# A megakernel of four transformer blocks: head rotation of its third attention split into single vector instructions among the units, group transposes of its second attention moved to DMA

**Trace summary.** One profiled execution on the slowest core, in us unless ns is written; L12 is line 12 of the kernel. 1 busy time (PEld: TensorE's weight loads), 2 busy tenths in 40 slices (PEclk: granted clock), 3 DMA queues, 4 the chain that ended last, 5 costly groups with the idle time before them and its releaser, 6 DMA issues.

```text
span 1334.5 us, 30516 instructions
## 1 busy us (share of the span) xinstructions
PE 1067.7 (80%) x11431; PEld 706.6 (53%) x11431; DVE 1070.0 (80%) x2450; ACT 755.0 (57%) x1410; POOL 723.7 (54%) x799
## 2 busy tenths in 40 slices
PE   5840599990599999559998639989889899986998
PEld 2520499970333333437886516656666655653555
DVE  7889577757899999587896699999998576669784
ACT  4436433330499999324442449999999433325432
POOL 5797677757101230023343269989988647771461
PEclk9975799995755555768999855555555799997999
DMA  9952355543099999327783249999998211110000
GB/s 357 403 236 86 92 126 130 130 139 95 4 200 192 191 194 200 83 68 179 207 207 103 56 94 163 164 157 171 167 167 145 73 45 59 48 49 24 24 25 32
DMA packets 397826, 176.30 MB, mean 132 GB/s; under 512 B 360817, under 2 KB 379505, under 8 KB 395249
## 3 DMA queue, kind: packets, MB, share of 16 engines
q1 hardware_dynamic: 391584, 158.78, 51.9%
q0 software_dynamic: 4800, 13.11, 3.2%
q10 hardware_dynamic: 1296, 2.48, 0.6%
HBM read 63.04 MB, written 22.81 MB: 64 GB/s over the span
## 4 chain that ended last, share of the span: by engine, by line
PE 38%; DVE 21%; ACT 13%; issue 13%; POOL 8%; DMA 6%; ACTq 0%; SPq 0%; POOLq 0%; DVEq 0%
PE s_all L1096 24%; PE bank L1096 4%; ACT arena L1962 4%; POOL ffbuf L868 2%; ACT arena L1907 2%; PE s_all L1314 2%; PE s_all L1507 2%; PE bank L1314 1%; ACT s_all L1951 1%; DVE xt_lo L2080 1%; DVE stats L2059 1%; POOL c_lo L1001 1%; DVE ffbuf L2424 1%; PE s_all L1103 1%; ACT arena L1759 1%
## 5 line engine op out<-in xcount | busy, mean ns | idle before, releaser
L1096 PE MATMUL s_all<-xt_hi,arena 128*96 128x128 f16 (+2 forms) x1448 | 201.2, 276 | 11.3 <-DVE ffbuf L2424 5.8
L1907 ACT ACTIVATE arena<-s_all,small 128x1024 int16<-128x1024 f32 x128 | 154.0, 1204 | 8.3 <-DVE small L2592 5.4
L1507 PE MATMUL s_all<-arena 32*128 32x512 f16 x256 | 130.1, 610 | 10.4 <-ACT arena L1907 9.2
L1096 PEld LDWEIGHTS s_all<-xt_hi,arena 128*128 128x128 f16 (+1 forms) x1448 | 104.8, 106 | 61.6 <-DVE xt_lo L2080 5.9
L1962 ACT ACTIVATE arena<-ffbuf,small 128x256 f32<-128x256 f32 x256 | 114.4, 496 | 22.4 <-DVE small L2671 22.4
L1103 PE MATMUL s_all<-zeros 128*128 128x512 f16 x124 | 39.4, 480 | 106.0 <-DVE moments L2065 57.7
L788 POOL TENSOR_TENSOR arena<-arena,ws_col 128x768 f16<-128x768 f32 (+1 forms) x36 | 50.3, 1398 | 135.5 <-PE bank L1096 120.8
L893 POOL DMA_INDIRECT arena<-rows,slot_misc x24 | 27.8, 1157 | 173.1 <-DVE slot_misc L2226 161.8
L1573 PE MATMUL s_all<-arena 32*128 32x256 f16 x512 | 86.9, 399 | 35.2 <-DVE small L2671 31.9
L1096 PE MATMUL s_all<-arena 128*96 128x96 f16 (+4 forms) x1260 | 103.7, 248 | 7.4 <-DVE arena L2430 4.4
L1096 PEld LDWEIGHTS s_all<-arena 128*96 128x96 f16 (+4 forms) x1260 | 84.8, 115 | 29.3 <-issue 9.7
(11 more groups left out here) (414 smaller groups left out, 2886.9 us busy)
## 6 DMA issues: line engine op xcount, KB each, us to landing
arena<-in_w_pairs SPq DMA_DIRECT2D x16, 1024.0 KB, 9.8
arena<-in_w_experts SPq DMA_DIRECT2D x48, 320.0 KB, 4.4
arena<-in_w_blocks SPq DMA_DIRECT2D x36, 384.0 KB, 3.1
slots<-zeros SPq DMA_DIRECT2D x1, 8064.0 KB, 32.0
outs<-xn SPq DMA_DIRECT2D x63, 128.0 KB, 2.0
arena<-in_w_attn SPq DMA_DIRECT2D x4, 512.0 KB, 10.1
arena<-arena SPq DMA_TRANSPOSE x91, 3.3
x<-in_x_in SPq DMA_DIRECT2D x2, 512.0 KB, 4.6
```

Of the source, the lines that this page charges most:

```text
L1096: m = nc.tensor.matmul(outp, lhs, rhs, start=(first and n == 0), stop=(last and n == len(steps) - 1), skip_group_check=True)
L1507: m = nc.tensor.matmul(bank[2 * (n % S2_BUFS) + h][:, :], turned2[s][0][r:r + 32, i * P:(i + 1) * P], turned2[s][1][r:r + 32, h * HALF:(h ...
L1907: nc.scalar.activation(p2_pair[j % P2_PAIRS][:, first:first + T].bitcast(I16), s2[n % S2_BUFS], ACT.Exp, bias=small[:, 1, s * L2_UNITS + v ...
```

**Timings so far.**

| what | before |
|---|---|
| median of 3 runs | 1334.95 us (1334.15 to 1339.55) |
| the profiled execution: time, span | 1336.36 us, 1334.5 us |
| PE, DVE, ACT, POOL busy over the span | 80%, 80%, 57%, 54% |
| mean granted TensorE clock | 0.757 |
| shares of the chain that ended last | PE 38%, DVE 21%, ACT 13%, issue 13%, POOL 8%, DMA 6% |

**Computes.**

```python
# layer 2: 16 heads of 16; 512 queries of x times 512 keys of both batches in the tiles of the kernel
q = fq_sym((ln(x) @ Wq + bq) * scale);  k, v = fq_sym of (cond @ Wkv + bkv)      # 8-bit steps
attn = softmax(q @ k.T);  attn = fq_unsigned(attn);  x += gate * ((attn @ v) @ Wp + bp)

# layer 4: 32 heads of 8, rotary positions, a causal and masked part and an adapter part
q = q * cos + rotate_half(q) * sin;  k = k * cos + rotate_half(k) * sin
w = softmax(q @ k.T / sqrt(8) + mask);  o = w @ v
a = tanh(gate) * softmax(q @ a_k.T / sqrt(8));  o = o + a @ a_v
x += gate * (o @ Wo)

# layer 6: amax = max(abs(w_block 128x128)), used to scale weights to fp8
```

**Patch.** In layer 4 the rotation of the keys and queries of heads 8 to 31 becomes six parts (keys and queries of heads 8 to 15, 16 to 23, 24 to 31) of eight instructions each; one instruction (`rotate_step`) follows each of units 0 to 15, and one follows every second unit from 16 to 78. GpSimd's staging waits for the part that it needs. `normalise` takes a buffer of its own for its product, as the old one is in use by the rotation for longer. In layer 2 the keys and queries of groups 1 to 3 are transposed by two DMA transposes a group on SyncE's queue, between the probabilities' transposes, and the transposes on TensorE and copies on ScalarE go away. GpSimd's maximum over all partitions moves from the end of layer 1 to the end of layer 2.

```diff
@@ -316,6 +316,7 @@
         av_w = part("av_w").rearrange("p (t c) -> p t c", t=NT)
         NSPLIT = L4_GROUPS * (HPG - 1)
         ahl = region[:, 2 * R:2 * R + NT * NSPLIT * VC].bitcast(F16).rearrange("p (a t c) -> p a t c", a=2, t=NT)
+        weighted4 = region[:, 2 * R + NT * NSPLIT * VC:2 * R + NT * NSPLIT * VC + D]
         mask_sb = ffbuf[:, 0:2 * T].rearrange("p (b q k) -> p b q k", b=B, q=2)
         masked = ffbuf[:, 2 * T:3 * T].rearrange("p (s h k) -> p s h k", s=2, h=2)
         amax_f = small[:, 7, 8:16].rearrange("p (t h) -> p t h", t=2)
@@ -477,6 +478,7 @@
         a4_c = sem("a4_c")
         a4_ce = sem("a4_ce")
         a4_ready = sem("a4_ready")
+        a4_rot = sem("a4_rot")
         a4_mask = sem("a4_mask")
         a4_gate = sem("a4_gate")
         f6_ctx = sem("f6_ctx")
@@ -543,8 +545,8 @@
 
         G = {}
         for l in ATTN_LAYERS:
-            for name in ("sums", "s", "nb", "exp", "pv", "free", "chain", "ot", "oh", "ol", "y") + \
-                        (("staged", "pool", "tp", "te") if l == 2 else ()):
+            for name in ("sums", "s", "exp", "pv", "free", "ot", "oh", "ol", "y") + \
+                        (("nb", "staged", "pool", "tp", "te") if l == 2 else ("chain",)):
                 G[l, name] = sem(f"g{l}_{name}")
 
         def whole(k):
@@ -637,6 +639,15 @@
             def turn_probabilities2():
 
                 for j in range(L2_ALL // 2):
+                    if j % (L2_UNITS // 2) in (5, 7):
+                        g, n = j // (L2_UNITS // 2) + 1, j % (L2_UNITS // 2) // 2 - 2
+                        if g < L2_GROUPS:
+                            sp.wait_ge(G[2, "staged"], g + 1)
+                            if g > 1:
+                                sp.wait_ge(G[2, "s"], (g - 1) * L2_UNITS)
+                            sp.dma_start(turned2[g % 2][n].rearrange("p (t q) -> p t q", t=NT),
+                                         staging2[n][g % 2].rearrange("p t h c -> p (t h c)"),
+                                         transpose=True).then_inc(G[2, "te"], 16)
                     sp.wait_ge(G[2, "exp"], 2 * j + 2)
                     if j >= P2T_PAIRS:
                         sp.wait_ge(G[2, "pv"], 2 * (j - P2T_PAIRS) + 2)
@@ -1050,8 +1061,8 @@
                     if u % 4 == 2:
                         adapter_maximum(n // 4)
                     if g + 1 < L4_GROUPS:
-                        if g == 1 and u == 2:
-                            pool.wait_ge(a4_ready, 4 + 3)
+                        if g % 2 and g + 1 < L4_GROUPS and u == 2:
+                            pool.wait_ge(a4_rot, 8 * (g + 1))
                         if u in (2, 3):
                             stage_queries(g + 1, u - 2)
                     if n < 2:
@@ -1059,8 +1070,8 @@
                     if n in (4, 5):
                         stage_keys(1, 2, n - 4)
                     if g + 2 < L4_GROUPS:
-                        if n == 8:
-                            pool.wait_ge(a4_ready, 3)
+                        if g % 2 == 0 and u == 8:
+                            pool.wait_ge(a4_rot, 8 * (g + 1))
                         if u in (8, 9):
                             stage_keys(g + 2, 1, u - 8)
                         if u in (12, 13):
@@ -1081,7 +1092,7 @@
                     attention4()
                 if l == 0:
                     pairs1()
-                if l == 1:
+                if l == 2:
                     pool.wait_ge(f6_wmax, 1)
                     nc.gpsimd.partition_all_reduce(cmax[:, 1, :], cmax[:, 0, :], P, RMAX).then_inc(f6_all, 1)
 
@@ -1484,14 +1495,6 @@
                 m.then_inc(a2_vtp, 1)
 
 
-                def turn_group(g, s, n):
-
-                    if n == 0:
-                        pe.wait_ge(G[2, "staged"], g + 1)
-                        pe.wait_ge(G[2, "free"], g)
-                    pe.wait_ge(G[2, "te"], g * 2 + n)
-                    turn_heads(s, n, 6 + g % 2)
-
                 def turn_heads(s, n, b):
                     for i in range(NT):
                         m = nc.tensor.transpose(bank16[b][:, i * P:(i + 1) * P],
@@ -1502,7 +1505,7 @@
                     g, v = n // L2_UNITS, n % L2_UNITS
                     s, r, i = g % 2, 32 * (v // NT), v % NT
                     if v == 0:
-                        pe.wait_ge(G[2, "te"], g * 2 + 2)
+                        pe.wait_ge(G[2, "te"], 2 + 32 * g)
                     for h in range(2):
                         m = nc.tensor.matmul(bank[2 * (n % S2_BUFS) + h][:, :], turned2[s][0][r:r + 32, i * P:(i + 1) * P],
                                              turned2[s][1][r:r + 32, h * HALF:(h + 1) * HALF], start=True, stop=True)
@@ -1540,8 +1543,6 @@
                         scores(n + S2_BUFS)
                     if n >= P2_LAG:
                         values(n - P2_LAG)
-                    if g + 1 < L2_GROUPS and v in (12, 18):
-                        turn_group(g + 1, 1 - g % 2, v // 18)
                 for n in range(L2_ALL - P2_LAG, L2_ALL):
                     values(n)
                 output_projection(2, "l2p")
@@ -1593,7 +1594,7 @@
                     pe.wait_ge(land4[j % HL_PAIRS], stored1(j % HL_PAIRS) + 16 * (j // HL_PAIRS + 1))
                     if n == 0:
                         pe.wait_ge(a4_vst, 1)
-                        pe.wait_ge(a4_ready, 4)
+                        pe.wait_ge(a4_ready, 3)
                     if u % (L4_UNITS // 2) == 0 and g:
                         pe.wait_ge(G[4, "free"], 2 * (g - 1) + half + 1)
                     for h in range(2):
@@ -1887,10 +1888,6 @@
                                              ACT.Copy)
                 m.then_inc(a2_v16, 1)
 
-                def copy_group(g, s, n):
-                    act.wait_ge(G[2, "tp"], g * 2 + (n + 1))
-                    nc.scalar.activation(turned2[s][n], bank16[6 + g % 2], ACT.Copy).then_inc(G[2, "te"], 1)
-
                 act.wait_ge(G[2, "tp"], 1)
                 nc.scalar.activation(turned2[0][1], bank16[6], ACT.Copy).then_inc(G[2, "te"], 1)
                 context4(6, 7)
@@ -1909,8 +1906,6 @@
                                          scale=scale_g[s][:, 0, i, h:h + 1],
                                          accum_out=small[:, 2, s * L2_UNITS + v:s * L2_UNITS + v + 1]
                                          ).then_inc(G[2, "exp"], 1)
-                    if g + 1 < L2_GROUPS and v in (14, 20):
-                        copy_group(g + 1, 1 - s, v // 20)
                 output_projection(2)
 
             def attention4():
@@ -2654,7 +2649,36 @@
                 rotate(kn, 0, first)
                 dve.wait_ge(a4_e, 2)
                 rotate(qn, 0, first)
-                rotate(kn, first, L4_HEADS)
+
+                def rotate_step(m, step):
+
+                    y = (kn, qn)[m % 2]
+                    h0 = first + m // 2 * first
+
+                    def tiles(buf, q):
+                        return buf.rearrange("p (b q) (h d) -> p q b h d", q=2, d=L4_DIM)[:, q][:, :, h0:h0 + first, :]
+
+                    wide = [P, B, first, L4_DIM]
+                    if step < 4:
+                        q, c = step % 2, step // 2 * 4
+                        v, w = tiles(y, q), tiles(tmp, q)
+                        sin = rope[:, 1, q, :].unsqueeze(1).unsqueeze(1).broadcast_to(wide)
+                        if m:
+                            dve.wait_ge(a4_rot, 8 * m)
+                        ins = nc.vector.tensor_tensor(w[:, :, :, c:c + 4], v[:, :, :, 4 - c:8 - c], sin[:, :, :, c:c + 4],
+                                                      ALU.mult)
+                    elif step < 6:
+                        v = tiles(y, step - 4)
+                        cos = rope[:, 0, step - 4, :].unsqueeze(1).unsqueeze(1).broadcast_to(wide)
+                        dve.wait_ge(a4_rot, 8 * m + 4)
+                        ins = nc.vector.tensor_tensor(v, v, cos, ALU.mult)
+                    else:
+                        c = (step - 6) * 4
+                        v, w = [buf.rearrange("p t (h d) -> p t h d", d=L4_DIM)[:, :, h0:h0 + first, c:c + 4]
+                                for buf in (y, tmp)]
+                        dve.wait_ge(a4_rot, 8 * m + 6)
+                        ins = nc.vector.tensor_tensor(v, v, w, ALU.add if c else ALU.subtract)
+                    ins.then_inc(a4_rot, 1)
 
                 def maxima(n):
                     g, u = n // L4_UNITS, n % L4_UNITS
@@ -2684,7 +2708,9 @@
                     tiles = NT // 2
                     o = bank[6 + half][:, 0:2 * tiles * HPG * VC].rearrange("p (t h c) -> p t h c", h=HPG, c=VC)
                     rs = small[:, 3, 32 * half:32 * half + 32].rearrange("p (t h) -> p t h", h=HPG)
-                    t_o = tmp[:, half, :].rearrange("p (t h d) -> p t h d", h=HPG, d=L4_DIM)
+                    t_o = weighted4.rearrange("p (t h d) -> p t h d", h=HPG, d=L4_DIM)
+                    if g or half:
+                        dve.wait_ge(G[4, "free"], 2 * g + half)
```

(6 more changed lines are left out.)

**After the run.** Slower: a run takes 0.9% more time than it did.

The changed kernel took 1348.83 us (median of 6 runs, 1343.78 to 1353.74), the one before 1338.70 us beside it; ratio 1.009, 95% interval 1.0072 to 1.0107 (ratios are estimated from all runs and need not be the quotient of the two medians, which is 1.0076 here). The change made the kernel slower by 0.9%.

A forecast was written before the change was run, and what follows sets the result against it. Layer 2 was taken as bound by TensorE, ScalarE and VectorE running level, layer 4 by a nearly full ScalarE. 1335 less 3 (layer 2) less 4 (layer 4: 10 won, 6 given back) made 1328, placed at 1328.5 us; range 1317 to 1340.

The forecast's parts named there:

- Layer 2, three of 5.2 us forecast: Layer 2: six transposes of 0.87 us leave TensorE, 5.2 us in all, of which 3 us are counted as won.
- what the DMA queue takes back: Layer 2: six added DMA transposes delay probability transposes and ScalarE waits; 3 us of 5.2 us stay won.
- the moved maximum costs nothing: GpSimd's maximum over partitions, moved to layer 2's end, lies off the chain of waits and counts as zero.
- Layer 4's first units, 10 us to win: Layer 4, units 0 to 7: three query rotations cost up to 12.8 us; 2.4 us stay, 10 us can be won.
- the forecast's price: Layer 4: one rotation instruction inside the loop costs VectorE 0.33 to 0.64 us.
- the first unit would hardly start earlier: Layer 4: unit 0's start hardly moves, as its scores wait for staged queries.
- What single instructions give back, 6 us with the first sixteen units: Layer 4: 48 rotation instructions inside the loop give back 0 to 8 us over 64 units; 6 us counted.
- the free time of VectorE: Layer 4: VectorE has 218 of 241 us filled, about 0.19 us free per unit.
- the upper bound: Layer 4: 0.64 us per rotation instruction, from eight that took 5.1 us beside a busy GpSimd.
- The rival that came true: Layer 4: every single rotation waits for GpSimd, 64 units at 2.2 us; with layer 2's stall about 1343 us; slower 0.16.
- a stall of layer 2's DMA queue: Layer 2: the DMA queue with six added transposes stalls; part of the rival's about 1343 us.

**Why the prediction was wrong.**

**Main cause.** The kernel became slower because the single rotation instructions of layer 4, each with two inputs in SBUF (the on-chip memory of the kernel's tiles), met GpSimd's 1.15 us subtractions, which read SBUF too, and waited until they ended. In units 16 to 79, with one rotation instruction to every two units, 28 of the 32 took 1.26 to 1.40 us instead of 0.28 to 0.42 us. VectorE then paced these units at 2.46 us instead of 2.01 us, 28.6 us lost. With nothing changed but the place of the rotation within the unit, two instructions earlier, the kernel took 1333.07 us instead of 1348.83 us (ratio to the kernel before 0.9964 instead of 1.009), and these units 139.9 us instead of 157.2 us. With GpSimd's subtraction cut in two and the rotation left where it was, it took 1328.89 us (0.9957), and these units 133.6 us.

**Layer 2, three of 5.2 us forecast: right, and somewhat low.** The forecast was that taking six transposes from TensorE and six copies from ScalarE, three engines that run level, wins 3 us after what the DMA queue takes back. Layer 2's units went from 181.1 to 176.7 us, 4.4 us, with TensorE 5.0 and ScalarE 5.5 us less busy, although the DMA engines' share rose from 0.98 to 1.01 over these units. With this half alone the kernel took 1329.88 us, ratio 0.9943 (0.9923 to 0.9963). That the moved maximum costs nothing fits this and was not tried apart.

**Layer 4's first units, 10 us to win: nearly right.** Units 0 to 15 went from 43.5 to 35.3 us, 8.2 us: the three blocks of eight rotations behind units 2, 4 and 6 had taken 15.4 us, and the sixteen single instructions in their place took 10.0 us, 0.62 us each, within the forecast's price. That the first unit would hardly start earlier was a small miss: the time from the end of the first rotation of queries to the first maximum fell from 6.6 to 5.0 us. TensorE began the scores 0.7 us sooner, and VectorE took them up 0.4 us after that; before, held by the keys' rotation, it had taken them up 1.3 us after.

**What single instructions give back, 6 us with the first sixteen units: the step that failed.** The forecast priced one instruction at 0.33 us (alone) to 0.64 us (an eighth of a block of eight beside GpSimd) and set that against the free time of VectorE. In units 16 to 79 it cost 1.23 us (39.4 us for 32), nearly twice the upper bound, and these units lost 28.6 us. The free time was smaller as well, 0.13 us a unit (128.7 less 120.5 us over 64 units) and not 0.19 us. The upper bound came from a block, and the rows of that block, VectorE first and then GpSimd, show that it is no bound for one instruction:

```profile
785.58 0.28 DVE L2628 TENSOR_TENSOR arena<-arena,rope 128x128 f32<-128x128 f32 x1
785.78 0.28 DVE L2627 TENSOR_TENSOR arena<-arena,rope 128x128 f32<-128x128 f32 x1
785.98 1.24 DVE L2628 TENSOR_TENSOR arena<-arena,rope 128x128 f32<-128x128 f32 x1
787.26 1.52 DVE L2633 TENSOR_TENSOR arena<-arena,rope 128x256 f32<-128x256 f32 x2
788.81 1.26 DVE L2636 TENSOR_TENSOR arena<-arena 128x256 f32<-128x256 f32 x1
789.99 0.41 DVE L2637 TENSOR_TENSOR arena<-arena 128x256 f32<-128x256 f32 x1
```

```profile
785.91 1.16 POOL L1001 TENSOR_TENSOR arena<-arena 128x512 f16<-128x512 f32 x1 [3.43 <-ACT arena L1970]
...
788.58 1.21 POOL L1001 TENSOR_TENSOR c_hi<-arena,c_hi 128x512 f16<-128x512 f32 x1
```

Two of the eight met one of GpSimd's subtractions of 1.16 and 1.21 us and took 1.24 and 1.26 us, and four took 0.28 to 0.41 us, as alone; of the single ones in units 16 to 79 nearly every one met such a subtraction.

**The rival that came true.** The forecast named a wait of every single rotation behind GpSimd as its strongest way to a slower time, at 2.2 us a unit and 1343 us with a stall of layer 2's DMA queue, and took it for unlikely. The wait came and the stall did not. The price that the forecast gave it was low by its own rows: VectorE was busy for 1.80 us a unit (218.25 us of 241 us at 1.99 us a unit), and one instruction of 1.3 us to two units makes 2.45 us by this estimate. Measured were 2.46 us.

**Why the wait was nearly the whole of GpSimd's instruction each time.** With chance meetings a wait would be half a subtraction in the mean. But the meeting repeats itself. One event, the end of a unit's masking of scores on VectorE, starts both ways: ScalarE's exponentials and cast, with GpSimd's subtraction 0.17 us behind the cast, and VectorE's next steps (a subtraction, the next maximum and masking) up to the rotation. In one instance the masking ended at 842.71 us, the subtraction began at 844.48 us and the rotation at 844.51 us, 1.8 us later both; 28 times the rotation came 0.02 to 0.04 us behind. That the two ways are equally long is a coincidence of this placement. In the first 16 units VectorE was as full (35.2 of 35.2 us), yet only two of 16 instructions took more than 1.2 us; there most of the subtractions that met a rotation began when GpSimd's own instruction before them ended, and not behind ScalarE's cast. This account is read from start times; what the runs show is that the repeated wait goes when the rotation is moved or GpSimd's subtraction is cut in two.

The wait itself is the rule of the Trainium skill, page "SBUF — State Buffer", sections "Who interferes with whom" and "Summary: rules for kernel authors": a VectorE instruction with two SBUF inputs contends with a GpSimd instruction that reads SBUF, and the one that comes second is blocked until the first has finished. The trace agrees: a rotation that started 0.03 us behind a subtraction of 1.15 us took 1.27 us, one that started 0.04 us ahead took 0.28 us, and masking instructions with one SBUF input kept 0.41 us.

**The sum.** Measured in the traces: 4.4 us won in layer 2, 8.2 us in layer 4's first units, 1.3 us behind unit 80, 3.0 us in the stretches ahead of the two layers' units, 0.1 us at the end, and 28.6 us lost: 11.6 us lost in sum, against spans of 1346.0 and 1334.5 us, a ratio that stands for 12 us and medians that lie 10.1 us apart. Why the stretch before layer 2 differs by 2.1 us stays open; runs with the same code there differ by more (with the whole change the first maximum of layer 2 came at 359.44 us, with layer 2's half alone at 366.06 us).

**What to carry to other kernels.**

An instruction of VectorE with two SBUF inputs, put singly into a loop in which GpSimd reads SBUF, is priced at its own time plus the rest of the GpSimd instruction that it may meet (here 0.28 us and up to 1 us), not at an eighth of what a block of eight cost. Where the loop is periodic, look at the start times of both engines: a collision can repeat in every period, and then moving the instruction by one or two places, or cutting GpSimd's instruction in two, can give back most of it (17 and 24 us of 28.6 us here). And a VectorE that reads 100% busy may be waiting: compare the mean length of its instructions with what they take alone.

**What was not expected of the hardware.**

- The profile counts the wait as busy time of VectorE: the same operation shows 289 ns alone and 1.26 us behind GpSimd, with no idle time before it; the whole of units 16 to 79 reads 156.7 us busy of 157.2 us.
- Both sides can be the one that waits, and each lost 0.13 to 0.14 us less than what was left of the other's instruction. A rotation with 1.12 us of a subtraction left lost 0.99 us (1.27 instead of 0.28 us); GpSimd's pair of halves lost 0.11 us with 0.24 us of a rotation left (1.40 instead of 1.29 us), and 0.24 us with 0.38 us left (1.53 us).
- GpSimd's maximum over all partitions takes 0.39 us, but GpSimd showed no work for 5.7 us ahead of it and 7.4 us behind it, with nothing in the profile that it waited for. In the old place it was 5.8 us ahead; behind it a cast came after 8.1 us, put down to VectorE, and another 7.1 us without a shown wait followed that cast. The cause stays open.
